# Cross-attention and routed FFN: kept rows summed earlier and x added by VectorE, unit 0 on split weights, down weights rounded ahead of unit 0

### Which function is being tuned?

```python
# x (4, 256, 256), ctx (4, 256, 64), fp32; H = 4 heads, k = 76 of 256, E = 2 experts, FF = 1024
def xattn(h, adj, Wq, Wk, gamma_raw):
    sim = einsum('bhnd,bhmd->bnm', heads(h @ Wq.T), heads(h @ Wk.T)) / (sqrt(16) * 4)
    mask = sim >= top_k(sim, 76)[..., -1:]
    A = sigmoid(sim) * mask
    A = (A + swapaxes(A, -1, -2)) * 0.5
    g = sigmoid(gamma_raw)
    return (1 - g) * adj + g * A

def ffn(x, gate_w, w_gate, w_up, w_down):          # 1024 tokens, each by one of two experts
    probs = softmax(x @ gate_w.T); sel = argmax(probs); top_w = probs[sel]
    y = (silu(x @ w_gate[sel].T) * (x @ w_up[sel].T)) @ w_down[sel].T
    return y * top_w

x = x + xattn(ctx, layernorm(x), ...)
x = x + ffn(layernorm(x), ...)
```

### What does the change do?

PE no longer multiplies x by the identity (`mix_x` is gone): VectorE adds x to the sums into a new tile `x1`, from which it takes moments and margins and ScalarE centres the rows. `mix_kept` runs its transposes first, as transposes. It stands behind `up(first)` for batch 1 and behind `up(first + 2)` for batches 2 and 3; `count_before` stands one step later in the latter. Unit 0 takes the split path of units 1 to 4 in its gate and up products. `gu_raw` holds five pieces, so the DMA of pieces 5 to 7 waits for the split of pieces 0 to 2. ScalarE rounds all pieces of the down weights before segment 0, and GpSimd's subtractions for them stand inside segments 0 to 2. GpSimd and ScalarE have a new order at the start. VectorE has one round of ranking fewer between a batch's moments and its routing.

```diff
+    STAGE = 5
+    DOWN_AT = (0, 2, 3, 6)
-        gu_raw = sb("gu_raw", [P, E * GU_E])
+        gu_raw = sb("gu_raw", [P, STAGE, GUP])
+        x1 = sb("x1", [P, R, D])
# SyncE
+                if i >= STAGE:
+                    sp.wait_ge(gu_lo_ready, i - STAGE + 1)
# TensorE
-            def mix_x(t):
-                pe.wait_ge(ln_mixed, t + 1)
...
-                for r in range(R):
-                    pe.matmul(mix_ps[:, r, :], ident[:, :], rows[:, R * t + r, XC:XC + D], start=(r == 0), stop=False,
-                              skip_group_check=True)
             def mix_kept(t):
                 pe.wait_ge(kept_ready, t + 1)
...
                 for r in range(R):
+                    for s in range(R):
+                        pe.matmul(mix_ps[:, r, P * s:P * (s + 1)], sig2[:, s, P * r:P * (r + 1)], ident[:, :],
+                                  start=(r == 0 and s == 0), stop=False, is_transpose=True, skip_group_check=True)
                 for r in range(R):
-                    pe.matmul(mix_ps[:, r, :], ident[:, :], sig2[:, r, :], start=False, stop=False, skip_group_check=True)
-                for r in range(R):
-                    for s in range(R):
-                        mm = pe.matmul(mix_ps[:, r, P * s:P * (s + 1)], sig2[:, s, P * r:P * (r + 1)], ident[:, :],
-                                       start=False, stop=True, skip_group_check=True)
+                    mm = pe.matmul(mix_ps[:, r, :], ident[:, :], sig2[:, r, :], start=False, stop=True, skip_group_check=True)
                 mm.then_inc(mixed_ready, 1)
# up(): the branch for whole(u) with xt_f and gu_raw is gone
+                        if n == 0 and j == 0 and i == 1:
+                            pe.wait_ge(gu_lo_ready, PIECES)
# segment(b)
-                if b < B - 1:
-                    mix_x(b + 1)
                 for n in range(first, end + 2):
                     if n < end:
                         up(n, expert[n // G])
+                    if b < B - 1 and n == (first if b == 0 else first + 2):
+                        mix_kept(b + 1)
...
                     if first <= n - 1 < end:
                         transpose_h(n - 1)
+                    if b == 0 and n == first + 2 or 0 < b < B - 1 and n == first + 3:
+                        count_before(b + 1)
                     if first <= n - 2:
                         down(n - 2, expert[(n - 2) // G])
...
-                        if n == first + 1:
-                            mix_kept(b + 1)
-                        if n == first + 2:
-                            count_before(b + 1)
# ScalarE
-                    if b < B - 1 and n == end + 1:
-                        for i in range(PIECES * b // 2, min(PIECES, PIECES * (b + 1) // 2)):
-                            split_down(i)
             copy_projections(0)
             split_gate_up(0)
             copy_sim(0)
             sigmoid2(0)
-            split_gate_up(1)
-            mix_ln1(0)
             act.dma_start(gate_sb[:, :, :], gate_w.partition_broadcast(P)).then_inc(gate_in, 16)
             copy_projections(1)
-            split_gate_up(2)
+            split_gate_up(1)
             copy_sim(1)
             copy_projections(2)
+            split_gate_up(2)
+            mix_ln1(0)
+            copy_sim(2)
             split_gate_up(3)
-            copy_sim(2)
...
+            copy_projections(3)
             split_gate_up(4)
-            copy_projections(3)
+            copy_sim(3)
             split_gate_up(5)
+            sigmoid2(1)
             centre(0)
-            sigmoid2(1)
-            copy_sim(3)
             split_gate_up(6)
             split_gate_up(7)
             for t in range(1, B):
                 mix_ln1(t)
+            for i in range(PIECES):
+                split_down(i)
# VectorE
+            def add_mixed(t):
+                dve.wait_ge(mixed_ready, t + 1)
+                dve.wait_ge(ln_mixed, t + 1)
...
+                return step(nc.vector.tensor_tensor(x1[:, :, :], mix_ps[:, :, :], rows[:, R * t:R * (t + 1), XC:XC + D],
+                                                    ALU.add))
# route(): reads x1 less its mean, and no longer waits for row_ready
-                stats2(t)
+                stats2(t, add_mixed(t))
+                placed = route(t)
                 if not last:
                     rank(t + 1, 2 if t else 0)
-                placed = route(t)
-                if not last:
-                    rank(t + 1, 3 if t else 1)
                 destinations(t, placed)
# GpSimd
             pool.wait_ge(kept_ready, 1)
+            split_gate_up(5)
             rstd_of_x1(0)
+            split_gate_up(6)
+            sort_rows(0)
+            split_gate_up(7)
             scale_of_x(R, B * R)
-            sort_rows(0)
-            for i in range(5, PIECES):
-                split_gate_up(i)
...
                     if b < B - 1 and n == first + 2:
                         rstd_of_x1(b + 1)
                         sort_rows(b + 1)
+                    if n < end and n in DOWN_AT:
+                        split_down(2 * DOWN_AT.index(n))
+                        split_down(2 * DOWN_AT.index(n) + 1)
...
-                if b < B - 2:
-                    for i in range(PIECES * b // 2, PIECES * (b + 1) // 2):
-                        split_down(i)
```

More of the change, by code:

```diff
@@ L125, in xattn_ffn_kernel @@
         gate_sb = h[:, 0, :].rearrange("p (e d) -> p e d", e=E)
-        xt_f = sb("xt_f", [P, KD * P])
         ht_f = sb("ht_f", [P, 2, 512])
@@ L176, in late @@
             return u in SEGMENTS[-1]
-        def whole(u):
-            return u in SEGMENTS[0]
         def held(eng, value, low, high):
@@ L222, in _ @@
                     sp.dma_start(rows[:, R:, XC:XC + D], x_tiles[:, R:, :]).then_inc(x_rest_in, 16)
-                sp.dma_start(gu_raw[:, GUP * i:GUP * (i + 1)], w_gate_up[:, GUP * i:GUP * (i + 1)]).then_inc(w_in[i], 16)
+                if i >= STAGE:
+                    sp.wait_ge(gu_lo_ready, i - STAGE + 1)
+                sp.dma_start(gu_raw[:, i % STAGE, :], w_gate_up[:, GUP * i:GUP * (i + 1)]).then_inc(w_in[i], 16)
                 sp.dma_start(d_raw[:, DP * i:DP * (i + 1)], w_down[:, DP * i:DP * (i + 1)]).then_inc(w_in[i], 16)
@@ L273, in similarities, with mix_kept @@
                               start=True, stop=True).then_inc(sim_ready, 1)
-            def mix_x(t):
-                pe.wait_ge(ln_mixed, t + 1)
+            def mix_kept(t):
+                pe.wait_ge(kept_ready, t + 1)
                 if t:
-                    pe.wait_ge(row_ready, R * t)
                     pe.wait_ge(dest_ready, t)
@@ L283, in mix_x @@
                 for r in range(R):
-                    pe.matmul(mix_ps[:, r, :], ident[:, :], rows[:, R * t + r, XC:XC + D], start=(r == 0), stop=False,
-                              skip_group_check=True)
-            def mix_kept(t):
-                pe.wait_ge(kept_ready, t + 1)
+                    for s in range(R):
+                        pe.matmul(mix_ps[:, r, P * s:P * (s + 1)], sig2[:, s, P * r:P * (r + 1)], ident[:, :],
+                                  start=(r == 0 and s == 0), stop=False, is_transpose=True, skip_group_check=True)
                 for r in range(R):
-                    pe.matmul(mix_ps[:, r, :], ident[:, :], sig2[:, r, :], start=False, stop=False, skip_group_check=True)
-                for r in range(R):
-                    for s in range(R):
-                        mm = pe.matmul(mix_ps[:, r, P * s:P * (s + 1)], sig2[:, s, P * r:P * (r + 1)], ident[:, :],
-                                       start=False, stop=True, skip_group_check=True)
+                    mm = pe.matmul(mix_ps[:, r, :], ident[:, :], sig2[:, r, :], start=False, stop=True, skip_group_check=True)
                 mm.then_inc(mixed_ready, 1)
@@ L300, in count_before @@
                 pe.wait_ge(sel_ready, t + 1)
-                pe.wait_ge(row_ready, R * (t + 1))
                 two = sel[:, R * t:R * (t + 1)]
@@ L315, in transpose_x @@
                     mm = pe.matmul(xt_ps[:, P * k:P * (k + 1)], ux[:, u % NUX, XC + P * k:XC + P * (k + 1)], ident[:, :],
-                                   start=(k == 0), stop=late(u) or whole(u) or k == KD - 1, is_transpose=True, skip_group_check=True)
+                                   start=(k == 0), stop=late(u) or k == KD - 1, is_transpose=True, skip_group_check=True)
                 mm.then_inc(xt_ready, 1)
@@ L327, in up @@
                     pe.wait_ge(h_ready, n - 1)
[L328 to L331, removed]
                 for j in range(2):
-                    if whole(u):
+                    for i, (a, w) in enumerate(((xt_hi, gu_hi), (xt_hi, gu_lo), (xt_lo, gu_hi))):
+                        if g == 0 and j == 0 and i == 0:
+                            pe.wait_ge(xt_hi_ready, u + 1)
+                        if n == 0 and j == 0 and i == 1:
+                            pe.wait_ge(gu_lo_ready, PIECES)
+                        if g == 0 and j == 0 and i == 2:
```

(56 more changed lines are left out.)

### Where does the old version spend its time?

One profiled execution on the slowest core, in us unless ns is written; L12 is line 12 of the kernel. 1 busy time (PEld: TensorE's weight loads), 2 busy tenths in 40 slices (PEclk: granted clock), 3 DMA queues, 4 the chain that ended last, 5 costly groups with the idle time before them and its releaser, 6 DMA issues.

```text
span 171.3 us, 2442 instructions
## 1 busy us (share of the span) xinstructions
PE 131.7 (77%) x629; PEld 99.6 (58%) x629; DVE 92.9 (54%) x336; ACT 76.5 (45%) x154; POOL 76.2 (44%) x96
## 2 busy tenths in 40 slices
PE   7541999601999630899977859997989999999980
PEld 4311467401546420687766648776757788888870
DVE  0599995899960999961599700122001435353330
ACT  2186550991234650346614674662433625262310
POOL 5069567749714248932248389236632000102022
PEclk9855557955589996599999999999999999999999
DMA  3899990012000003000001300000411000000000
GB/s 88 255 345 400 398 355 4 0 35 62 0 0 0 2 35 86 38 4 0 0 0 62 95 34 0 0 0 29 126 67 62 0 0 6 31 0 29 4 2 31
DMA packets 6157, 11.50 MB, mean 67 GB/s; under 512 B 959, under 2 KB 3391, under 8 KB 6144
## 3 DMA queue, kind: packets, MB, share of 16 engines
q1 hardware_dynamic: 4960, 8.94, 15.5%
q0 software_dynamic: 816, 2.12, 3.3%
q10 hardware_dynamic: 368, 0.30, 0.5%
HBM read 9.10 MB, written 2.38 MB: 67 GB/s over the span
## 4 chain that ended last, share of the span: by engine, by line
PE 63%; DMA 9%; ACT 7%; DVE 7%; issue 5%; POOL 5%; SPq 1%; POOLq 1%; DVEq 0%; ACTq 0%
PE gu_ps L344 27%; PE y_ps L375 7%; PE y_ps L368 5%; PE gu_ps L336 5%; DMA d_raw<-w_down_dram 4%; PE mix_ps L284 4%; PE ht_ps L354 3%; DMA sorted_rows<-rows,dest 3%; PE mix_ps L291 2%; DMA ux<-sorted_rows 2%; PE gu_ps L272 2%; DVE gate_prod L706 2%; PE mix_ps L294 2%; POOL sorted_rows L850 2%; PE y_ps L246 2%
## 5 line engine op out<-in xcount | busy, mean ns | idle before, releaser
L870 POOL DMA_INDIRECT out_dram<-o,ux x9 | 8.9, 991 | 39.6 <-DVE o L754 35.6
L656 DVE MAX8 top<-left 128x8 f32<-128x256 f32 x72 | 26.5, 406 | 0.0
L521 ACT ACTIVATE silu<-gu_ps,ux 128x512 f32<-128x512 f32 x18 | 12.4, 688 | 30.6 <-PE gu_ps L344 25.9
L666 DVE MATCH_REPLACE8 left<-top,left 128x256 f32<-128x256 f32 x64 | 25.5, 402 | 0.0
L812 POOL TENSOR_TENSOR gu_lo<-gu_raw,gu_hi 128x512 fp32r<-128x512 f32 x16 | 20.0, 1281 | 10.2 <-ACT gu_hi L488 10.2
L857 POOL TENSOR_TENSOR h<-h,silu 128x512 f32<-128x512 f32 x10 | 12.7, 1275 | 22.7 <-ACT h L533 22.7
L344 PE MATMUL gu_ps<-gu_hi,xt_hi 128*128 x64 | 21.4, 415 | 0.9 <-ACT xt_hi L500 0.7
L344 PE MATMUL gu_ps<-gu_hi,xt_lo 128*128 x64 | 20.1, 395 | 0.0
L344 PE MATMUL gu_ps<-gu_lo,xt_hi 128*128 x64 | 20.1, 395 | 0.0
L368 PE MATMUL y_ps<-d_raw,ht_f 128*128 x80 | 18.8, 382 | 0.0
L737 DVE SCALAR_TENSOR_TENSOR h<-gu_ps,w2r,silu 128x512 f32<-128x512 f32 x8 | 6.0, 750 | 20.8 <-PE gu_ps L344 20.8
(11 more groups left out here) (114 smaller groups left out, 256.3 us busy)
## 6 DMA issues: line engine op xcount, KB each, us to landing
gu_raw<-w_gate_up_dram SPq DMA_DIRECT2D x8, 512.0 KB, 10.4
d_raw<-w_down_dram SPq DMA_DIRECT2D x8, 256.0 KB, 11.0
ux<-sorted_rows SPq DMA_DIRECT2D x9, 130.0 KB, 2.1
rows<-x_dram SPq DMA_DIRECT2D x1, 768.0 KB, 9.1
rows<-x_dram SPq DMA_DIRECT2D x1, 256.0 KB, 2.9
h<-gate_w_dram ACTq DMA_DIRECT2D x1, 256.0 KB, 5.9
ctx_sb<-ctx_t_dram SPq DMA_DIRECT2D x1, 192.0 KB, 6.8
out_dram<-o,ux POOLq DMA_INDIRECT x9, 2.4
```

What stands on the lines that cost most here:

```text
L521: nc.scalar.activation(silu[:, n % 2, :], gu_ps[2 * (n % 2)][:, :], ACT.Silu, scale=ux[:, n // G % NUX, RSTD:RSTD + 1]).then_inc(silu_read ...
L656: ins = nc.vector.max(top8[:, n % 2, r, :], of)
L666: removed[r] = step(nc.vector.match_replace(left[:, r, :], top8[:, n % 2, r, :], of, LOWEST))
L870: nc.gpsimd.indirect_dma_start(out=out[:, :], out_offset=bass.IndirectOffsetOnAxis(ap=ux[:, u % NUX, ID:ID + 1].bitcast(U32), axis=0), in_ ...
```

### What were the times without the change?

| | |
|---|---|
| median of 3 runs | 173.98 us (173.58 to 174.38) |
| the profiled execution's own time | 173.06 us |
| its span | 171.3 us |
| busy: PE, PEld | 131.7, 99.6 us |
| busy: DVE, ACT, POOL | 92.9, 76.5, 76.2 us |
| mean granted clock of TensorE | 0.88 |

### What did the forecast say?

One chain through four segments (PE sums, VectorE routing, GpSimd scatter, next units' load) sets the end. Unit 1's delay, gains and h's wait: 5.8 - 4 + 2, about 3.5 to 4 us slower; 177.0 us, between 173.5 and 180.0.

### What happened to the run time?

Run time went up by 2.6%.

| | before | after |
|---|---|---|
| median | 173.78 us (172.65 to 174.38, 4 runs) | 178.75 us (177.21 to 180.79, 4 runs) |
| ratio | | 1.0264, 95% interval 1.0168 to 1.0361 |
| the profiled execution: time, span | 173.06, 171.3 us | 179.16, 177.4 us |

The kernel became slower by 5.0 us.

A forecast was written before the change was run, and what follows sets the result against it.

The forecast's parts named there:

- The path ahead of unit 0: Start, before unit 0: GpSimd's later scatter and scale of x delay ScalarE's copy of unit 0's x from 43.05 to 54.5 us.
- three terms of the sum: Unit 1 starts 5.8 us later, segments 1 and 2 give back about 4 us, h's wait adds 2 us.
- Two losses: Unit 1 starting 5.8 us later, and h waiting behind GpSimd's two scatters, entered in the sum as 2 us.
- one gain: Segments 1 and 2 give back about 4 us from work removed from the chain.
- 36.13 + 4 + 5: GpSimd's scatter began at 36.13 us; GpSimd some 4 us later, pieces 5 and 6 at 2.5 us each ahead: about 39.5.
- ScalarE's late piece 4: Before unit 0: ScalarE rounds piece 4 only behind project(3), making GpSimd some 4 us later.
- its four parts: Product of ident and x gone (1.71 us), sums as transposes (0.45 a batch), no centring wait (about 1.1), 2.18 of down weights gone.
- half of the 1.71 us of the product of ident and x: Before units 1 and 2: about half the removed product's time is lost again, as products behind start before the clock has risen.
- its own sentence: Segments 1 and 2: counting after the second half makes h wait behind GpSimd's two scatters, 2 to 3 us in each.

### Why was the prediction right, and which terms of it were too small?

The main cause of the 5.0 us is the new order of GpSimd's queue ahead of the first FFN unit: pieces of the gate and up weights stand before the scatter of batch 0 and before the scale of x, ScalarE waits 11.2 us for that scale, and TensorE for ScalarE. With this order alone put back the kernel took 172.46 us instead of 178.75. A second cause, two thirds as large, is the later place of the sums and the count of batches 2 and 3 in TensorE's queue: with this alone put back it took 174.41 us. With both back it took 166.17 us, under the 173.78 of before, so the rest of the change gains.

The forecast was 177.0 us, between 173.5 and 180.0, and slower; the time was 178.75. The path ahead of unit 0 was forecast rightly, and three terms of the sum had the wrong size. Two losses were set too low (by 1.2 and 2.7 us) and one gain too low (by 1.6 us), so part of the nearness of the number is luck.

- GpSimd's scatter of batch 0 was forecast for 39.5 us, the end of the scale of x for 47, ScalarE's copy of unit 0's x for 54.5, the end of the first half of unit 0 and of the sums for 61. They came at 39.9, 47.5, 54.65 and 61.1. These steps hold, though not all terms were written out: 36.13 + 4 + 5 is 45, and only GpSimd's idle time ahead of the old scatter makes 39.5 of it; the two scatters (2.5 us) are needed to reach 47. Taking ScalarE's 4.2 us of down weights out of that line, by rounding them inside its 11.2 us wait, gave 2.6 us.
- Behind ScalarE's late piece 4, GpSimd was to be 4 us later; it was 4.6 us. As a loss of its own it is smaller: with GpSimd's order back, rounding piece 4 earlier gave 2.0 us more. There ScalarE's centred rows held the scatter, in part because TensorE's last similarities came 2 us later in that execution.
- Unit 1 was to start 5.8 us later; it started 7.0 us later, though the sums ended 5.5 us later, as forecast. The chain behind the sums grew by 1.5 us, where the forecast had 0.3. Left out was that VectorE's two gate products took 1.5 us each, where they took 0.43 before, because GpSimd split down weights at the time. The page "SBUF — State Buffer" of the Trainium skill, section "SBUF: two separate sides", says that a VectorE instruction with two SBUF inputs and a GpSimd instruction that reads SBUF exclude each other for the whole instruction. The trace agrees: the products took 0.48 us each when the split was moved away. But that move gave no time (179.89 us), since the count and the centred rows hung on the second half of unit 0 just as long. So the missed 1.2 us cannot be put down to the products alone: the work of ScalarE and GpSimd on that second half is a second bound of the same length, and the sum had neither.
- The segments of units 1 to 4 were to give back about 4 us: with the old place of sums and count, they took 53.5 us against 59.2 before, 5.6 us less. The gain was there, and larger. Which of its four parts gave how much was not run apart. One part, that half of the 1.71 us of the product of ident and x would be lost again to a clock that rises later, came out as 0.7 us in the changed kernel (the 24 gate and up products behind it took 6.53 us, 5.79 before), but as 2.2 us with the old place of sums and count (7.97) and 1.0 us with both orders back (6.83).
- Counting after the second half was to make h, GpSimd's product that TensorE transposes, wait behind GpSimd's two scatters, 2 to 3 us in each of the two segments: TensorE waited 2.9 us in each. The step that failed is the sum: it entered this wait with 2 us for both segments, though its own sentence makes 4 to 6 of it. Putting the old place back took 4.7 us out of the two segments. With 5.8 - 4 + 5 the forecast would have been 6.8 us slower; the measured terms, 7.0 - 5.6 + 4.7, make 6.1, the difference of the two spans.

### What carries over to other kernels?

Before moving work on a helper engine ahead of a transfer, follow its queue to the slowest consumer. Here five small instructions (the scale of x, 2.6 us on GpSimd) moved behind 7.5 us of weight splitting. With the down weights behind them in ScalarE's queue, unit 0's x came to TensorE 11.6 us later, though it lay transposed only 3.8 us later. A gap on an engine (11.2 us on ScalarE) is where its new work belongs, not behind what the gap waits for. And when a product is moved to a later place in TensorE's queue to spare its wait, look at what else waits for its result: here TensorE idled 4.7 us more, as h queued behind two scatters.

### What did the runs show of the hardware that was not expected?

- VectorE's tiny instructions can take a microsecond. With the old place of sums and count, `minus_mean` (128x2, one SBUF tensor) took 1.07 us and ended with GpSimd's subtraction of down weights beside it, and `sel` (128x2) took 1.16 us and ended with GpSimd's product h beside it; both took 0.17 us where GpSimd did nothing. The moments of the 256-element rows, beside the same subtraction, kept their 0.38 us each.
- After equal idle times of 2.9 us, the 16 down products behind them took 4.70 us in segment 1 and 3.46 us in segment 2. In the stretch from 99 to 106 us the granted clock was 0.76, that is, part of it at the 1.2 GHz level; in the kernel with the old place of sums, which idled 1.1 us there, it was 1.00. With the same 2.9 us in segment 1 the products took 5.04 us in the run with GpSimd's old order and 3.47 us in the one with piece 4 rounded earlier as well. An idle of that length can cost more than itself, and does not always.
